# Weight quantisation in chunks of 352 columns beside earlier batches, an unrolled attention loop, and a reordered setup, in a fused cross-attention and feed-forward kernel

## The chip, the cores and the metric

One core of one Trainium2 chip. The metric is the device time of one execution in microseconds (us), the median of the runs shown. PE is TensorE's matmul, PEld its weight load, DVE is VectorE, ACT ScalarE, POOL GpSimd, SP the engine that issues most DMAs; a q behind an engine's name (ACTq) marks what its instruction queue issues.

## The reference

x is 32 batches of 100 tokens by 512, ctx 32 batches of 361 rows by 256. All inputs are f32.

1. q = headnorm(layernorm(x) Wq + bq), 16 heads of 32. The first 345 rows of ctx give k and v through Wk and Wv (k head-normed); the last 16 rows ("dca") give a second k and v through Wkv_dca. ctx = softmax(q k^T / sqrt(32)) v + softmax(q kd^T / sqrt(32)) vd, and x1 = x + ctx Wo + bo.
2. Feed-forward on t = layernorm(x1): out = x1 + bitlinear(silu(bitlinear(t, w1)) * bitlinear(t, w2), w3), hidden width 1408.

```python
def _act_quant(x):
    scale = 127.0 / jnp.clip(jnp.max(jnp.abs(x), axis=-1, keepdims=True), EPS)
    return jnp.clip(jnp.round(x * scale), -128, 127) / scale
def _weight_quant(w):
    scale = 1.0 / jnp.clip(jnp.mean(jnp.abs(w)), EPS)
    return jnp.clip(jnp.round(w * scale), -1, 1) / scale
```

bitlinear is an rms norm, _act_quant of it, and a product with _weight_quant of the weight: each weight becomes -1, 0 or 1 times one scale, and that scale needs the mean of |w| over the whole weight first.

## The kernel before, in words

**Order.** Every engine has its own program, written as one function per step and played in order; semaphores tie them together. Attention runs as 35 steps and more: a setup (lines 388 to 441 on SP, and the steps -3, -2 and -1 of each engine's body), then steps 0 to 34, in which batch b's scores stand beside the projections of batches b+1 and b+2 and the output of b-2. Steps 0 to 4 and 25 to 34 are written out; steps 5 to 24 are a hardware loop of two passes over ten steps (steps, line 340). Then 25 feed-forward tiles of 128 tokens, of which 16 are a loop of two passes over eight (tsteps).

**Attention in one step.** PE multiplies in f32 split into a high and a low part, three matmuls for one (product, line 636). Per batch there are three row chunks of k and v, four groups of four heads, and queries in tiles of 125 rows, which four of five batches project. For each group g: scores (line 769) into four banks Z; DVE's maxima of two heads at a time (row_max, line 1518), with a copy of the dca scores between the two (line 1513); ACT's exp of each head (softmax, line 1143); PE's transposes of the result into one bank PT (turn_p, line 779), of which ACT copies each before the next may be written (copy_pt, line 1157); PE's product with v (line 794). scores of the next group wait for all four exps. turn_d (line 802) writes a bank whose former content ACT's affine_k (line 1125) must have read. project_o and project_q are the long stretches of PE alone in a batch, 12 matmuls of 512 columns each.

**Setup.** SP issues the loads of Wkd, wk, yd, the first y and x, wq, Wvd, wv, wo and the second y, then waits for the dca values and keys, stores them to memory, waits for that, loads the block of batch 0 (load_dca) and only then loads x's second tile and the third y. On PE, step -2 projects k of batch 0, the dca keys 2 and 3, the dca values, the column sums of wq (sum_wq), and turns the dca keys; step -1 projects q of tile 0 (it waits for q_ready, Wq's low part), transposes x's second tile (line 691), and projects k and v further. DVE subtracts those sums and centres Wq (flatten, centre), centres the biases, and makes the low part of each weight (low_w, line 1395) from the high part that ACT makes (high_w, line 1061). DVE's step -2 ends with refine_dca and norm_dca; line 1423 spreads the value biases for fold_bias.

**Weights.** Each of w1, w2, w3 lies in HBM as 128 x 5632. They are read twice through two buffers RW: 12 pieces of 1408 columns for the sums of |w| in batches 1 and 2 (sum_piece, line 1039: ACT's Abs with accumulation), and 12 pieces again for quantising in batches 29 to 31, four a batch. One group rounds a piece on ACT (line 1047), DVE clips it between the next group's two maxima (line 1585), and behind that group's exps ACT writes the ternary result (line 1053), issues the load of the piece after next into the freed buffer (line 1035) and rounds the next. The feed-forward's first transpose waits for all pieces (f_quant).

```python
            def weight_pieces(b, g):
                ...
                for m in rounded_in_front(b, g):
                    ternary_piece(m)
                if pieces(TERNARY, b):
                    round_piece(pieces(TERNARY, b)[g])
```

ACT calls it at four places in a batch, each behind the last exp of group g; places are counted 1 to 4 here for g = 0 to 3.

**Feed-forward tile.** PE: gate and up products of t in three chunks of 512, 512 and 384 columns (ups), the transpose of the next tile's input, the transposes of the former tile's rounded z (turn_h, line 973), its product with w3 (down). ACT: silu of each gate chunk (swish), z rounded for the former tile (line 1317), copies of transposes, the square of the normed input (line 1299), and the square of all of z with its sum (square_z, line 1310). DVE: z of each chunk (hidden, line 1773), the next tile's norm, the largest |z| over 1408 columns (z_max, line 1780), the mean (means, line 1726), and the factors (lines 1732 to 1737), with two powers by POOL between. The rounding of z waits for these factors, so for sum and maximum over the whole row.

## Time and profile before

| | us |
|---|---|
| median of 3 runs | 1310.24 (1309.41 to 1313.18) |
| the profiled execution, its own time | 1306.65 |
| its span, first to last instruction | 1304.80 |
| PE busy in the span | 1165.5 (89%) |
| DVE busy | 972.7 (75%) |
| ACT busy | 932.7 (71%) |
| POOL busy | 737.6 (57%) |
| attention's first scores start at | 109.30 |
| the feed-forward's first transpose starts at | 1056.02 |

Starts are counted from the span's start. Each step is recognised by DVE's maximum of the dca scores (line 1522), which runs once in each batch's step, 32 times from 132.2 to 1019.1. Granted clock 1.00 is TensorE's 2.4 GHz, 0.5 its 1.2 GHz; means lie between.

### The profile page before, as it was taken

Reading aid. Unit: us, or ns where it says so; the run is one execution under the profiler, and the core shown is the slowest. Engines: PE = TensorE matmul, PEld = TensorE weight load, DVE = VectorE, ACT = ScalarE, POOL = GpSimd, SP = SyncE. Lnnn points to the kernel's source line nnn. Section 1 sums busy time; section 2 is a strip of 40 time slices with the busy share of each in tenths; the row PEclk is TensorE's granted clock in tenths of the full one; section 3 lists DMA queues with packets and bytes.
Section 4 is the critical chain, followed back from the end, with each engine's and each line's share of the span. In section 5 each row is a group of like instructions: output and inputs, shape, how many; then the busy total and the mean of one; then the engine's idle time right before and its main releaser. Section 6 shows DMA issues by size and latency. Waiting matters only on the chain.

```text
span 1304.8 us, 30302 instructions
## 1 busy us (share of the span) xinstructions
PE 1165.5 (89%) x10276; PEld 836.4 (64%) x10276; DVE 972.7 (75%) x1929; ACT 932.7 (71%) x2246; POOL 737.6 (57%) x518
## 2 busy tenths in 40 slices
PE   5538888999999999999999999999877659999997
PEld 2326666777777777777777777777655425555554
DVE  5727756888988897789888888888764257777774
ACT  1326878777877777778777887788888447777775
POOL 2337655778777786678777877777731022222221
PEclk8769979999999999999999999999987579999999
DMA  6022343111111111111121111211133011111110
GB/s 208 32 85 75 84 140 95 38 34 32 38 32 32 40 33 37 34 31 26 36 49 33 24 32 33 51 24 24 45 94 106 23 53 61 54 57 56 50 55 33
DMA packets 76270, 69.29 MB, mean 53 GB/s; under 512 B 47704, under 2 KB 55896, under 8 KB 76120
## 3 DMA queue, kind: packets, MB, share of 16 engines
q1 hardware_dynamic: 71608, 49.02, 13.8%
q10 hardware_dynamic: 4512, 18.36, 4.5%
q8 instruction: 84, 1.38, 0.5%
q14 instruction: 66, 0.54, 0.1%
HBM read 51.09 MB, written 16.25 MB: 52 GB/s over the span
## 4 chain that ended last, share of the span: by engine, by line
PE 64%; ACT 15%; issue 7%; DVE 6%; POOL 5%; DMA 2%; ACTq 1%; SPq 0%; DVEq 0%; POOLq 0%
PE PJ L642 27%; PE PT L779 9%; PE Z L769 5%; PE CTX L794 5%; ACT Pb L1143 3%; PE Z L960 3%; ACT ZQ L1317 3%; ACT Zsq L1310 3%; PE CTX L812 2%; PE PJ L726 2%; PE PJ L984 2%; PE PT L973 2%; POOL kr L504 2%; ACT PTs L1157 1%; ACT Tsq L1299 1%
## 5 line engine op out<-in xcount | busy, mean ns | idle before, releaser
L504 POOL TENSOR_TENSOR kr<-kvar,half 128x16 f32<-128x16 f32 (+1 forms) x96 | 314.0, 3271 | 81.8 <-DVE kvar L1485 74.3
L1143 ACT ACTIVATE Pb<-Z,nmax 100x345 f32<-100x345 f32 x512 | 277.7, 556 | 20.6 <-DVE SD L1513 15.8
L1518 DVE TENSOR_REDUCE nmax<-Z 100x2 f32<-100x690 f32 x256 | 220.0, 869 | 42.4 <-PE Z L769 42.4
L1157 ACT ACTIVATE PTs<-PT 128x400 f32<-128x400 f32 (+1 forms) x384 | 193.7, 504 | 75.8 <-PE PT L779 72.3
L779 PE MATMUL PT<-ident,Pb 100*128 100x100 f32 (+1 forms) x1536 | 211.0, 261 | 33.1 <-ACT PTs L1157 32.5
L779 PEld LDWEIGHTS PT<-ident,Pb 100*128 100x128 f32 (+1 forms) x1536 | 168.0, 151 | 87.0 <-issue 52.0
L960 PE MATMUL Z<-W,XQT 128*128 128x512 fp8e4 (+1 forms) x600 | 128.7, 365 | 1.6 <-issue 0.8
L1143 ACT ACTIVATION_READ_ACCUMULATOR Pb<-Z,nmax 100x1 f32 x512 | 109.2, 213 | 0.0
L504 POOL TENSOR_TENSOR qr<-qvar,half 125x16 f32<-125x16 f32 x26 | 78.5, 3018 | 46.6 <-DVE qvar L1467 46.6
L501 POOL TENSOR_TENSOR KT0low<-KF,KT0high 128x512 fp32r<-128x512 f32 (+1 forms) x48 | 57.9, 1206 | 71.0 <-DVE KT0high L1500 71.0
L960 PEld LDWEIGHTS Z<-W,XQT 128*128 128x128 bf16 x600 | 58.9, 98 | 60.5 <-issue 4.9
L794 PE MATMUL CTX<-PTs,V 128*32 128x100 f32 (+1 forms) x3072 | 96.8, 261 | 0.3 <-ACT PTs L1157 0.3
L501 POOL TENSOR_TENSOR KT1low<-KF,KT1high 128x512 fp32r<-128x512 f32 (+1 forms) x48 | 58.8, 1225 | 62.9 <-DVE KT1high L1500 62.9
L794 PEld LDWEIGHTS CTX<-PTs,V 128*32 128x32 f32 (+1 forms) x3072 | 67.3, 113 | 24.6 <-issue 18.8
L603 POOL TENSOR_TENSOR fs<-fs,ones_half 128x2 f32<-128x2 f32 (+1 forms) x27 | 18.4, 680 | 111.5 <-DVE fs L1726 111.5
L1773 DVE SCALAR_TENSOR_TENSOR WS<-Z,fs,SG 128x512 f32<-128x512 f32 (+1 forms) x75 | 52.8, 704 | 35.3 <-ACT SG L1329 30.4
L1478 DVE TENSOR_TENSOR Kb<-PJ,Bk 128x512 f32<-128x512 f32 (+1 forms) x96 | 65.6, 684 | 17.9 <-PE PJ L642 8.2
L504 POOL TENSOR_TENSOR fs<-fs,half 128x1 f32<-128x1 f32 (+1 forms) x52 | 32.0, 615 | 78.4 <-DVE fs L1749 78.4
L1125 ACT ACTIVATE KF<-PJ,norm 128x512 f32<-128x512 f32 (+1 forms) x96 | 71.9, 749 | 0.9 <-ACT RW L1039 0.9
L1483 DVE TENSOR_REDUCE kvar<-Ksq 128x16 f32<-128x512 f32 (+1 forms) x96 | 65.0, 677 | 5.7 <-ACT Ksq L1112 5.6
L984 PE MATMUL PJ<-W,HQT 128*128 128x512 fp8e4 x275 | 68.7, 384 | 0.3 <-ACT HQT L1338 0.3
L1112 ACT ACTIVATE Ksq<-Kb 128x512 f32<-128x512 f32 (+1 forms) x96 | 60.0, 625 | 11.4 <-DVE Kb L1478 10.9
(216 smaller groups left out, 2988.0 us busy)
## 6 DMA issues: line engine op xcount, KB each, us to landing
Yf<-yT SPq DMA_DIRECT2D x32, 361.0 KB, 3.5
XC<-x_scratch SPq DMA_DIRECT2D x25, 256.0 KB, 2.8
out<-OUT SPq DMA_DIRECT2D x25, 256.0 KB, 2.0
Xb<-x SPq DMA_DIRECT2D x25, 250.0 KB
x_scratch<-X SPq DMA_DIRECT2D x25, 250.0 KB
RW<-w1r ACTq DMA_DIRECT2D x8, 704.0 KB, 4.2
RW<-w2r ACTq DMA_DIRECT2D x8, 704.0 KB, 4.1
RW<-w3r ACTq DMA_DIRECT2D x8, 704.0 KB, 4.1
```

What stands on the lines that cost most here:

```text
L501: pool.tensor_tensor(dst, full, high.bitcast(F32), ALU.subtract).then_inc(ready, 1)
L504: pool.tensor_tensor(dst, src, half[0:rows, 0:n], ALU.pow).then_inc(ready, 1)
L642: mm = pe.matmul(out_, l, r, start=n == 0, stop=n == len(terms) - 1)
L779: mm = pe.transpose(PT[0:ROWS[c], j * S1:j * S1 + S1], Pb[0:S1, g % 2, j, c * P:c * P + ROWS[c]], ident[0:S1, 0:S1])
L794: mm = pe.matmul(CTX[HD * j:HD * j + HD, g * S1:g * S1 + S1], V[b[1] % 2][0:K, c, HD * h:HD * h + HD], PTs[CH * (g % 2) + c][0:K, j * S1:j ...
L960: mm = pe.matmul(bank_[:, 0:NCOL[n]], XQT[t[1] % 2][:, c * P:c * P + P], W12[w][:, c * HID + NOFF[n]:c * HID + NOFF[n] + NCOL[n]], start=c ...
L984: mm = pe.matmul(YB[:, :], HQT[:, k * P:k * P + P], W3[:, k * QD:k * QD + QD], start=k == 0, stop=k == HC - 1)
L1125: act.activation(KF[(b[1] + c) % 2][:, :, 0:R], src, ACT.Identity, bias=KB_, scale=KW).then_inc(kt_full, 1)
L1143: act.activation(Pb[0:S1, g % 2, j, :], S[j][0:S1, 0:MAIN], ACT.Exp, bias=nmax[:, h:h + 1], accum_out=rsum[b[1] % 2][:, h:h + 1]).then_inc ...
L1157: act.activation(PTs[CH * (g % 2) + c][0:ROWS[c], :], PT[0:ROWS[c], 0:GROUP * S1], ACT.Copy).then_inc(pt_copied, 1)
L1478: dve.tensor_tensor(Kb[c][0:R, :], bk_[0:R, :], Bk[0:R, :], ALU.add).then_inc(k_biased, 1)
L1518: dve.tensor_reduce(nmax[:, h:h + 2], Z[0:S1, 2 * i:2 * i + 2, 0:MAIN], X, ALU.max, negate=True).then_inc(s_max, 1)
```

## The change

- **Quantising.** The second reading of the weights goes in 48 chunks of 352 columns, four in each of the batches 8 to 19, at the same four places. Batches 29 to 31 have none. The sums keep their 12 pieces.
- **Unrolled.** steps writes out all 35 steps; the feed-forward's loop stays.
- **Setup.** x's second tile is loaded before the second y, the third y before the stores of the dca keys. Bk's load goes on the queue of the norms, ahead of ACT's wait for wk, and DVE waits for it alone. PE projects dca keys 2 and 3 before the transpose of x's first tile and sums wq behind it; dca keys are turned after all dca values. DVE flattens and centres Wq in the middle of step -2 and makes its low part there, centres Bq between the dca norms, and makes Wv's low part first in step -1; the spread of value biases follows the q bias. ACT's high parts of Wv, Wo and Wq move into step -2.
- **Feed-forward.** Squares and maxima of z are taken by chunk, each behind its chunk, into zsum and zmax; one DVE sum over three (before the mean) and one maximum over three follow.

The semaphores' counts follow (z_squared and z_largest count by chunk, dk_log is folded into dk_rstd). The diff, cut to its core:

```diff
+CHUNK = 352
+CHUNKS = 3 * QC * HID // CHUNK
...
+        zmax, zsum = (sb(n, [P, 2, 3]) for n in ("zmax", "zsum"))
...
-            for k in range(5):
-                body((0, k))
-            with eng.Fori(0, 2) as i:
-                for k in range(5, 15):
-                    body((i, k))
-            for k in range(25, BATCH + 3):
+            for k in range(BATCH + 3):
                 body((0, k))
...
-        TERNARY = {BATCH - 3: range(0, 4), BATCH - 2: range(4, 8), BATCH - 1: range(8, 12)}
+        TERNARY = {8 + k: range(NG * k, NG * k + NG) for k in range(CHUNKS // NG)}
...
+            load_x((0, 1))
             load_y((0, 1))
 
             sp.wait_ge(dv_copied, DT)
             sp.dma_start(vd_dram.rearrange("(t p) n -> p t n", p=P), VD[:, :, :]).then_inc(d_stored, 16)
+            load_y((0, 2))
             for part, ready in ((0, dkt_high), (1, dkt_low)):
                 sp.wait_ge(ready, DT)
                 sp.dma_start(kd_dram[part].bitcast(F32).rearrange("(g p) n -> p g n", p=P), KDT[part][:, :, :].bitcast(F32)).then_inc(d_stored, 16)
             sp.wait_ge(d_stored, 48)
             load_dca((0, 0))
-            load_x((0, 1))
-            load_y((0, 2))
             sp.wait_ge(o_ready, 1)
...
                 if live(next2):
                     freed((query(next1), q_biased, tile_num(tile(next1)) + 1), (live(b), v_copied, CH * num(b) + 3), (live(next1), kt_full, CH * num(next1) + 1))
                     project_k(next2, 0, B)
+                    if at(b, -2):
+                        for t in (2, 3):
+                            project_dca_k(t)
...
                 if query(next2):
                     freed((live(next2), k_biased, CH * num(next2) + 1))
                     turn_x(tile(next2), B)
+                    if at(b, -2):
+                        sum_wq()
...
                     project_k(next2, 1, A)
                     if at(b, -2):
-                        for t in (2, 3):
-                            project_dca_k(t)
                         project_dca_v(0)
-                        sum_wq()
...
                     project_k(next2, 2, B)
                     if at(b, -2):
-                        turn_dca(0)
-                        turn_dca(1)
                         for t in (1, 2, 3):
                             project_dca_v(t)
-                        turn_dca(2)
-                        turn_dca(3)
+                        for t in range(DT):
+                            turn_dca(t)
...
-            pe.wait_ge(f_quant, 12)
+            pe.wait_ge(f_quant, CHUNKS)
...
                 act.dma_start(norm[HD * j:HD * j + HD, :], norms).then_inc(norm_loaded, 16)
+            load_bias(Bk, bk, norm_loaded)
             act.wait_ge(wk_loaded, 16)
-            for dst, src in ((Bk, bk), (Bq, bq), (Bo, bo)):
+            for dst, src in ((Bq, bq), (Bo, bo)):
                 load_bias(dst, src, bias_loaded)
             for i, src in enumerate((bv, bvd)):
                 act.dma_start(bvT[:, i, :], src).then_inc(bias_loaded, 16)
...
-                n, c = divmod(m % 12, 4)
-                act.dma_start(RW[m % 2][:, :], raw[n][:, c * HID:c * HID + HID]).then_inc(f_loaded[m % 2], 16)
+                n, c = divmod(m, 4) if m < 12 else divmod(m - 12, CHUNKS // 3)
+                w = HID if m < 12 else CHUNK
+                act.dma_start(RW[m % 2][:, 0:w], raw[n][:, c * w:c * w + w]).then_inc(f_loaded[m % 2], 16)
...
-                act.activation(RW[m % 2][:, :], RW[m % 2][:, :], ACT.Copy, bias=MAGIC,
-                               scale=wscale[:, q // 4:q // 4 + 1]).then_inc(f_rounded, 1)
+                act.activation(RW[m % 2][:, 0:CHUNK], RW[m % 2][:, 0:CHUNK], ACT.Copy, bias=MAGIC,
+                               scale=wscale[:, q * 3 // CHUNKS:q * 3 // CHUNKS + 1]).then_inc(f_rounded, 1)
 
             def ternary_piece(q):
-                n, c = divmod(q, 4)
+                n, c = divmod(q, CHUNKS // 3)
                 act.wait_ge(f_clipped, q + 1)
-                act.activation(ternary[n][:, c * HID:c * HID + HID], RW[q % 2][:, :], ACT.Copy, bias=-MAGIC,
+                act.activation(ternary[n][:, c * CHUNK:c * CHUNK + CHUNK], RW[q % 2][:, 0:CHUNK], ACT.Copy, bias=-MAGIC,
                                saturate=False).then_inc(f_quant, 1)
-                if q + 2 < 12:
+                if q + 2 < CHUNKS:
                     act.wait_ge(f_quant, q + 1)
                     load_piece(12 + q + 2)
...
                     if at(b, 0):
                         for t in (1, 2, 3):
                             copy_dca_v(t)
-                        high_w(Wq, wqf, wq_centred, 2, wq_high)
-                        high_w(Wv, wvf, wv_loaded, 16, wv_high)
...
                     square_k(next1, 0)
                     if at(b, -1):
                         square_dca(1)
+                        high_w(Wv, wvf, wv_loaded, 16, wv_high)
                 if query(next1):
                     high_x(tile(next1), A)
+                    if at(b, -1):
+                        high_w(Wo, wof, wo_loaded, 16, wo_high)
...
                 if live(b):
                     copy_v(b, 0, A)
-                    if at(b, 0):
-                        high_w(Wo, wof, wo_loaded, 16, wo_high)
...
                 if live(next1):
                     square_k(next1, 1)
                     if at(b, -1):
                         square_dca(2)
+                        high_w(Wq, wqf, wq_centred, 2, wq_high)
                         square_dca(3)
+                        copy_dca_v(0)
                         rsqrt_dca()
-                        copy_dca_v(0)
...
-            def square_z(t):
+            def square_z(t, n):
                 k = t[1] % 4
-                act.wait_ge(z_done, 3 * tnum(t) + 3)
-                act.activation(Zsq, WS[:, k % 2, :], ACT.Square, scale=HID ** -0.5, accum_out=z_factor(t, SQUARES)).then_inc(z_squared, 1)
+                act.wait_ge(z_done, 3 * tnum(t) + n + 1)
+                r = slice(NOFF[n], NOFF[n] + NCOL[n])
+                act.activation(Zsq[:, r], WS[:, k % 2, r], ACT.Square, scale=HID ** -0.5, accum_out=zsum[:, k % 2, n:n + 1]).then_inc(z_squared, 1)
...
+                square_z(t, 0)
                 swish(t, 2)
+                square_z(t, 1)
                 if projects:
                     h_copy(prev, 2)
                 if prepares:
                     square_t(n)
-                square_z(t)
+                square_z(t, 2)
...
-                    w = RW[q % 2][:, :]
+                    w = RW[q % 2][:, 0:CHUNK]
                     dve.tensor_scalar(w, w, MAGIC - 1.0, MAGIC + 1.0, ALU.max, ALU.min).then_inc(f_clipped, 1)
...
                 if live(next1):
                     high_k(next1, 0)
                     var_k(next1, 2)
-                    if at(b, -1):
-                        centre_bias(Bq, 3)
-                        spread_bias_v()
                     norm_k(next1, 1)
                     if at(b, -1):
-                        low_w(Wq, wqf, wq_high, q_ready)
+                        low_w(Wv, wvf, wv_high, v_ready)
...
                     if at(b, -2):
                         low_w(Wk, wkf, wk_high, k_ready)
-                        dve.wait_ge(bias_loaded, 16 * 5)
+                        dve.wait_ge(norm_loaded, 16 * 6)
                         centre_bias(Bk, 1)
...
                 if query(next1):
                     bias_q(tile(next1), B)
+                    if at(b, -1):
+                        spread_bias_v()
...
                 if live(next1):
                     norm_k(next1, 2)
-                    if at(b, -1):
-                        low_w(Wv, wvf, wv_high, v_ready)
                 if live(next2):
                     bias_k(next2, 0, B)
                     if at(b, -2):
-                        dve.wait_ge(norm_loaded, 16 * 5)
                         centre_bias(Bkd, 2)
...
                 if live(next2):
                     norm_k(next2, 0)
                     if at(b, -2):
-                        var_dca(2)
+                        flatten(wqf[:, :, :])
+                        centre(wqf[:, :, :], QC, wq_centred, 2)
                     var_k(next2, 1)
                     if at(b, -2):
+                        var_dca(2)
+                        low_w(Wq, wqf, wq_high, q_ready)
                         var_dca(3)
-                        dve.wait_ge(wq_loaded, 16)
-                        flatten(wqf[:, :, :])
                     if at(b, -1):
                         low_w(Wo, wof, wo_high, o_ready)
...
@@ -1696,7 +1696,8 @@
                         refine_dca()
                         norm_dca(0)
                         norm_dca(1)
-                        centre(wqf[:, :, :], QC, wq_centred, 2)
+                        dve.wait_ge(bias_loaded, 16 * 4)
+                        centre_bias(Bq, 3)
                         norm_dca(2)
                         norm_dca(3)
...
-                    dve.wait_ge(z_squared, tnum(e) - 1)
+                    z = shift(e, -2)
+                    dve.wait_ge(z_squared, 3 * tnum(z) + 3)
+                    dve.tensor_reduce(z_factor(z, SQUARES), zsum[:, z[1] % 2, :], X, ALU.add).then_inc(z_summed, 1)
+                    dve.wait_ge(z_summed, tnum(z) + 1)
                 dve.tensor_scalar(factor(e, MEAN), factor(e, SQUARES), RMS_EPS, None, ALU.add).then_inc(mean_done, 1)
...
-            def z_max(t):
-                T, k = tnum(t), t[1] % 4
-                dve.wait_ge(z_done, 3 * T + 3)
-                dve.tensor_reduce(z_factor(t, LARGEST), WS[:, k % 2, :], X, ALU.max, apply_absolute_value=True).then_inc(z_largest, 1)
+            def z_max(t, n):
+                T, k = tnum(t), t[1] % 2
+                dve.wait_ge(z_done, 3 * T + n + 1)
+                dve.tensor_reduce(zmax[:, k, n:n + 1], WS[:, k, NOFF[n]:NOFF[n] + NCOL[n]], X, ALU.max, apply_absolute_value=True).then_inc(z_largest, 1)
+
+            def z_max_all(t):
+                T, k = tnum(t), t[1] % 2
+                dve.wait_ge(z_largest, 4 * T + 3)
+                dve.tensor_reduce(z_factor(t, LARGEST), zmax[:, k, :], X, ALU.max).then_inc(z_largest, 1)
...
+                z_max(t, 0)
                 hidden(t, 1)
                 if prepares:
                     t_moments(n)
+                z_max(t, 1)
                 hidden(t, 2)
                 if prepares:
                     t_norm(n)
-                z_max(t)
+                z_max(t, 2)
                 if prepares:
                     t_max(n)
+                z_max_all(t)
                 means(n)
```

## Rows read from the trace of the kernel before

**Rows 1.** The page's slices: busy tenths of PE in 40 equal slices of the span.

```profile
PE   5538888999999999999999999999877659999997
```

**Rows 2.** Windows: length, busy PE, PEld, DVE, ACT, POOL; PE clock, DMA share, GB/s.

```profile
168.98:206.63 37.65, 30.20 (x271) 22.75 (x270) 20.82 (x45) 29.22 (x70) 22.02 (x12) 0.86 0.43 128
343.02:425.48 82.46, 81.98 (x845) 63.77 (x844) 69.01 (x142) 64.22 (x178) 61.28 (x35) 1.00 0.15 36
478.76:565.97 87.21, 82.95 (x845) 63.67 (x844) 69.82 (x142) 64.34 (x178) 60.78 (x35) 1.00 0.14 35
594.15:729.86 135.71, 134.97 (x1400) 104.95 (x1399) 115.20 (x233) 106.64 (x293) 104.59 (x58) 1.00 0.15 35
701.66:729.86 28.20, 28.20 (x288) 22.00 (x287) 23.11 (x50) 21.61 (x60) 22.03 (x13) 1.00 0.15 36
916.64:951.65 35.01, 29.41 (x286) 22.58 (x285) 25.95 (x53) 28.01 (x65) 22.03 (x12) 0.96 0.24 65
951.65:985.78 34.13, 25.62 (x256) 18.78 (x254) 20.59 (x40) 28.39 (x58) 13.67 (x9) 0.89 0.29 91
985.78:1019.12 33.34, 25.18 (x224) 18.11 (x224) 14.72 (x28) 25.94 (x56) 2.18 (x2) 0.66 0.31 98
1019.12:1056.02 36.90, 18.28 (x130) 13.51 (x131) 9.55 (x25) 10.39 (x22) 3.14 (x6) 0.59 0.15 48
1061.00:1290.00 229.00, 219.20 (x1207) 120.01 (x1205) 174.69 (x356) 170.81 (x287) 55.35 (x119) 1.00 0.15 50
```

**Rows 3.** Timeline of PE, setup: start, length, instruction [idle before <- what ended it].

```profile
22.89 1.09 PE L691 MATMUL PJ<-ident,Xb 125*128 125x125 f32 x4 [4.74 <-DVE Kb L1478]
...
62.29 0.76 PE L642 MATMUL PJ<-Wqhigh,XNThigh 128*125 128x512 f32 x1 [12.60 <-DVE Wqlow L1395]
...
91.41 1.06 PE L691 MATMUL PJ<-ident,Xb 125*128 125x125 f32 x4 [21.17 <-DMA Xb<-x]
...
109.30 0.63 PE L769 MATMUL Z<-KT0high,QThigh 32*100 32x362 f32 x4 [3.07 <-issue]
```

**Rows 4.** Timelines of DVE and of SP's DMA issues, setup.

```profile
20.49 0.69 DVE L1378 TENSOR_REDUCE cmean<-Bk 128x16 f32<-128x512 f32 x1 [4.13 <-DMA bvT<-bvd]
...
59.86 2.28 DVE L1395 TENSOR_TENSOR Wqlow<-wqf,Wqhigh 128x2048 fp32r<-128x2048 f32 x1
...
86.39 0.49 SPq L398 DMA_DIRECT2D Xb<-x  x1
```

**Rows 5.** Timeline of ACT around the first whole weight pieces, batch 29.

```profile
927.85 1.49 ACT L1047 ACTIVATE RW<-RW,wscale 128x1408 f32<-128x1408 f32 x1
...
943.90 1.41 ACT L1053 ACTIVATE W<-RW 128x1408 fp8e4<-128x1408 f32 x1
945.33 0.40 ACTq L1035 DMA_DIRECT2D RW<-w1r  x1
945.83 1.47 ACT L1047 ACTIVATE RW<-RW,wscale 128x1408 f32<-128x1408 f32 x1 [0.53 <-ACT W L1053]
947.21 0.48 ACT L1157 ACTIVATE PTs<-PT 89x400 f32<-89x400 f32 x1
```

**Rows 6.** Timeline of PE: its waits after pieces on ACT, batches 1 and 29.

```profile
155.42 0.54 PE L779 MATMUL PT<-ident,Pb 100*128 100x100 f32 x4 [0.52 <-ACT PTs L1157]
...
930.06 0.39 PE L802 MATMUL PJ<-ident,DE 100*128 100x100 f32 x2 [0.74 <-ACT KF L1125]
...
939.20 0.53 PE L779 MATMUL PT<-ident,Pb 100*128 100x100 f32 x4 [1.80 <-ACT PTs L1157]
...
947.83 0.53 PE L779 MATMUL PT<-ident,Pb 100*128 100x100 f32 x4 [2.99 <-ACT PTs L1157]
```

**Rows 7.** Timelines of ACT, DVE and PE in one feed-forward tile.

```profile
1150.85 0.62 ACT L1299 ACTIVATE Tsq<-TN 128x512 f32<-128x512 f32 x1
...
1151.46 1.36 ACT L1310 ACTIVATE Zsq<-WS 128x1408 f32<-128x1408 f32 x1
...
1153.02 0.17 DVE L1726 TENSOR_SCALAR fs<-fs 128x2 f32<-128x2 f32 x1 [0.43 <-ACT Zsq L1310]
...
1156.24 0.66 PE L973 MATMUL PT<-ident,ZQ 128*128 128x128 f32 x4 [0.32 <-ACT ZQ L1317]
```

More of the change, by code:

```diff
@@ L1831, in _ @@
             last = (0, NT - 1)
-            dve.wait_ge(z_largest, NT)
+            dve.wait_ge(z_largest, 4 * NT)
             factors((0, NT + 1))
```

18 lines of the change are left out of this document (9 added, 9 removed).

## The prediction

> **What bounds the kernel now.** I read the page's slices first, then a table of windows cut by batch, then timelines. The slices [rows 1] show TensorE (PE) nearly always busy except in three places: the first eighth, a dent near two thirds, and the dent where attention hands over to the feed-forward. Batches are cut where VectorE (DVE) starts its line 1522, once in each step. An ordinary batch, the one from 701.66 [rows 2], lasts 28.20 us with PE busy all 28.20 and ScalarE (ACT) 21.61; five in a row take 135.71, a mean of 27.14, PE busy 134.97 and ACT 106.64. So PE sets the pace there and ACT has some 6 us to spare in a batch. Four things break this.
>
> - Setup. PE stands 4.74, 12.60 and 21.17 us before three of its steps [rows 3]: for the biased K of batch 0, for Wq's low part, and for the second tile of x.
> - The steps in which ACT handles whole weight pieces. A batch with sums takes 37.65, the three with ternary pieces 35.01, 34.13 and 33.34, and the stretch up to the first feed-forward transpose 36.90 [rows 2].
> - The seam of the loop. The three batches from 478.76 take 87.21; the same three of the first pass, from 343.02, take 82.46 [rows 2]. That is 4.75.
> - The feed-forward: PE is busy 219.20 of 229.00 [rows 2]. A tile is 50 matmuls (24, 4, 11 and 11), so the window's x1207 are 24.1 tiles of 9.5 us, with 0.41 idle in each; 0.32 of it is the wait for the rounded z [rows 7].
>
> The profiled execution took 1306.65 (span 1304.80 and 1.85 around it); the median of the runs, 1310.24, is 3.6 above it. The sum below is made against 1306.65.
>
> **Setup.** PE waits 21.17 for the second x tile because its load is issued at 86.39 [rows 4], behind SP's waits for the stored dca keys and eight loads of dca values. The change puts it before the second load of y, ahead of every such wait. The first wait: DVE stands 4.13 for the last of the small bias loads, at 20.49 [rows 4]; the change waits for Bk alone, issued before ACT's wait for wk, and PE's 4.74 should go with it. The 12.60 ends with Wq's low part, 2.28 at 59.86 [rows 4]. Before it stood the last square of K, held back on ACT by the copies of Wq and Wv, and on DVE Bq's centring and the spread value bias. Now the centred Wq, its copy and its low part come one step earlier; the spread goes behind the q bias. Together the waits are 38.5. What comes back: in the earlier step the dca norms now queue behind Wq's low part and Bq's centring, some 4 us of DVE work that used to lie in the later one (2.28 and about as much again; an estimate). And what is late next is the low part of Y of batch 1: DVE makes its high part only after a norm and Wv's low part, GpSimd after two low parts of dca keys; I put PE's wait for it at 5. So 38.5 - 4 - 5 = 29 to 30; I take **-29**. Wo's copy on ACT also moves ahead, and the four keys' matmuls of dca before the transpose of x; they fill time in which PE stood, and cost nothing unless the first wait stays. Wv's copy on ACT now stands before that of x's first tile and Wo's before the second square of K, each behind a wait for its load; a late load would hold all of that, which the lower bound covers. The second load of y after next is issued ahead of the key dumps: it holds SP until GpSimd's y_low, before the dca low parts which those dumps need anyway. Bounds: 17 (only the 21.17 goes, less 4) and 38.5. The 3.07 before the first scores [rows 3] I leave.
>
> **Seam.** Without the loop the excess of 4.75 goes. Unrolled code is fetched anew, but so was that of the first pass, whose three batches kept 82.46 [rows 2]. Bounds 0 and 4.75; I take **-4.7**, since the two stretches differ in nothing else.
>
> **End of attention.** The pieces leave the last three batches and the tail. The first goes back from 35.01 to 28.20: 6.8. In the second PE is busy 25.62 at a granted clock of 0.89, about 23 at full clock; with some ACT wait 24, so 10. In the third PE would need 25.18 x 0.66 = 16.6, ACT 25.94 less four pieces (4 x 2.88) = 14.4; neither bounds it, the chain from scores to maximum to exp to scores does. Between 16.6 and 28.2 I take 21, nearer to PE's: 12.3. In the tail of 36.90 the last 3.3 of pieces go, and some of what half clock costs (0.59 granted): 6. Sum **-35**. Bounds 24 (three times 6.8 and 3.3) and 45.
>
> **What the chunks cost in batches 8 to 19.** There are four in a batch, each at a place where a piece stood, behind the last exp of a head group. A whole piece takes ACT from 943.90 to 947.21: ternary 1.41, a load issue of 0.40 with its wait, round 1.47 [rows 5], 3.31 in all. ACT's squares take 0.62 for 512 columns and 1.36 for 1408 [rows 7], 0.83 ns a column, so 1056 columns fewer save 0.87 in each pass: 3.31 - 1.74 = 1.57 remains, since issue and wait stay whole. PE shows what it absorbs [rows 6]. At the first place the lone round of 1.49 (927.85 [rows 5]) made PE stand 0.74: 0.75 is hidden, so 1.57 leaves 0.8. At the third, 3.31 made it stand 2.99: 1.57 leaves 1.25. At the second, a sum piece of 1408 columns left 0.52, 1.80 came from 3.31, so 1.5 hides; at the fourth project_o lies between. That is 2.1. Two batches in five have less PE work; and over five batches ACT would have 106.64 + 20 x 1.57 = 138 in 135.71, so some more must show: 2.3 a batch, 12 batches, **+28**. Bounds: 0.8 a batch, 10; nothing hidden, 6.3 a batch, 75. On DVE the clip of 352 columns stands between two row maxima; ACT's exps of the first pair cover it, and a late clip would hold the third exp of that group. The loads are a quarter as long and issued a whole group before their use; 12 issues become 48, which is in the 0.40.
>
> **Feed-forward.** The chain is last hidden piece, square of z 1.36, DVE's mean (which waits 0.43 for it [rows 7]), roots, factors, rounding, PE. Squaring only the last 384 columns saves 0.85. The first chunk's square, 0.6, now stands before the last swish and delays the hidden piece by that; one small DVE sum is added before the mean, one small maximum behind the chunk maxima. That gains 0.3 at most of the 0.41 idle. 25 tiles at 0.3: **-7**. Bounds -10 (no idle left) and +5 (0.2 a tile lost).
>
> **Sum:** -29 - 4.7 - 35 + 28 - 7 = -47.7, so 1306.65 becomes 1259; with 3.6 for the median **1262**.
>
> **Rivals.**
> - *The next wait takes the setup's place*: PE moves from x's tile to Y's low part or to Wq. For it: DVE and GpSimd work in order, and every step moved stays on DVE. All of the 21.17 then comes back: 38.5 - 4 - 21 = 14 remains, and the time is 1277. Chance 0.14.
> - *The chunks hide*: PE's waits merge with its waits for DVE, and ACT catches up while PE projects. For it: ACT's 6 us; against it: the 0.74 behind a lone round. 1262 - 28 = 1234. Chance 0.10.
> - *The clock falls in batches 8 to 19.* In the batch from 168.98 PE ran at 0.86 granted, the 2.4 GHz level mixed with the 1.2 GHz level, with 7.4 us of PE idle in it (37.65 - 30.20). The same mean in the chunk batches makes 27.14 / 0.86, 4.4 more each, 53 in all: 1315. Against it: the seam's 87.21, with 4.3 of PE idle, kept 1.00 [rows 2], and my stalls are about 1 us. The Trainium skill (TensorE: Matmul & The Clock Gate, A second HAM failure mode: psum-queue depth-cycling) tells of a kernel whose short, frequent PE idle times alone made its clock swing between the two levels, which speaks against this change; by it the time would be the 1315. The seam's row does not bear it out. Chance 0.06.
> - *Slower: ACT becomes the bound.* Place: behind the last exp of each group in batches 8 to 19. Price: what the batch with six sums shows, 37.65 - 28.20 = 9.4 each, 113 in place of 28: 1347. It decides from the point where a chunk costs more than the 76 gained elsewhere, 6.3 a batch, that is when the load issue, the wait for the clip and the wait for the load each show in full. Chance 0.06.
>
> **How the numbers follow.** The forecast has 0.64. Its own spread is 9 for the chunks, 6 each for the setup and the end, 4 for the feed-forward, together some 13. The range takes in the first rival and most of the second: 1238 to 1292. A measurement of this kernel tells 0.3%, 4 us, from no change. Slower holds the last rival and about half of the clock's: 0.09. Same: 0.03. Faster: 0.88.
>
> **What would show it.** Right: the second x tile issued before 20 us and the first scores near 80 instead of 109.30; no 12.60; batches 8 to 19 near 29.5 on average at clock 1.00, with stalls of about 1 us before PE's lines 802 and 779; the last three batches near 28, 24 and 21; feed-forward tiles near 9.2; no seam. Wrong: a PE wait of over 10 us left in the setup, chunk batches over 33, or granted clock below 1.00 in them; feed-forward tiles above 9.5.

## The result, and the profile after

The changed kernel takes **1268.23 us** (median of 4 runs, 1266.71 to 1269.90) where the kernel before takes 1310.89 beside it: a ratio of 0.9675 with a 95% interval of 0.9659 to 0.9691. The forecast was 1262 in a range of 1238 to 1292. The profiled execution took 1267.11 with a span of 1265.2, so the spans differ by 39.6. Where that comes from:

| part | forecast | measured | from |
|---|---|---|---|
| setup, to the first dca maximum | -29 | -26.4 | 132.15 to 105.78 |
| seam of the loop | -4.7 | -4.7 | 87.21 against 82.46 before [rows 2]; measured by itself below |
| chunks in batches 8 to 19 | +28 | +31.8 | 385.7 against 358.6 - 4.7 |
| end of attention | -35 | -30.5 | 354.4 to 323.9 |
| feed-forward | -7 | -10.0 | 248.8 to 238.8 |

The chunks' stretch runs from the eighth of the dca maxima to the 21st, 316.84 to 702.53; the end runs from there to the feed-forward's first transpose at 1026.41. The parts sum to 39.8; between the first maximum and the eighth 0.2 came back. So the piece of the change that gives it its name, quantising in chunks beside earlier batches, gave 30.5 and took 31.8.

The page's slices after, busy tenths of PE and granted clock of PE, where [rows 1] had a first eighth with fives and a dent near two thirds:

```profile
PE   5588789999999899998999999999999759999998
...
PEclk9789889999999999999999999999999679999999
```

The 3 in the third slice is now an 8, of the one dent, 87765, a 7 and a 5 are left (attention's tail), and two lone eights stand where the chunks are.

Windows after, with the columns of [rows 2]: the setup from PE's first work to the first scores, the batches with the sums, four microseconds among them, one chunk batch, the next one, which has no output product (project_o), five chunk batches, the whole chunk stretch, and the last four parts of attention.

```profile
10.84:82.16 71.32, 51.83 (x160) 28.79 (x160) 57.39 (x86) 30.44 (x44) 33.80 (x20) 0.86 0.34 115
...
105.78:180.01 74.23, 59.16 (x543) 44.73 (x542) 44.59 (x91) 58.06 (x139) 43.99 (x24) 0.87 0.38 114
...
120.00:124.00 4.00, 4.00 (x36) 3.09 (x37) 2.12 (x4) 3.29 (x10) 1.06 (x1) 0.57 0.44 166
...
405.92:436.79 30.87, 28.76 (x288) 22.14 (x287) 25.34 (x53) 25.13 (x68) 22.12 (x12) 1.00 0.22 57
436.79:465.83 29.04, 25.55 (x270) 19.37 (x269) 23.29 (x49) 24.12 (x65) 23.13 (x12) 1.00 0.18 43
...
405.92:555.50 149.58, 137.78 (x1400) 105.65 (x1399) 121.86 (x252) 123.67 (x333) 105.93 (x57) 1.00 0.22 55
...
316.84:702.53 385.69, 358.55 (x3641) 275.43 (x3640) 316.12 (x652) 318.23 (x858) 273.05 (x148) 1.00 0.21 53
...
917.43:945.44 28.01, 28.01 (x288) 21.95 (x287) 22.85 (x50) 21.42 (x60) 21.98 (x12) 1.00 0.10 19
945.44:970.42 24.98, 23.36 (x260) 17.09 (x259) 17.13 (x36) 17.99 (x52) 13.43 (x10) 1.00 0.05 11
970.42:995.21 24.79, 21.14 (x222) 15.65 (x221) 11.31 (x24) 15.77 (x49) 2.18 (x2) 0.77 0.07 21
995.21:1026.41 31.20, 15.20 (x131) 11.03 (x129) 8.66 (x24) 5.92 (x18) 3.14 (x6) 0.72 0.17 56
```

A chunk batch lasts 30.87 where the ordinary one of [rows 2] lasts 28.20, with the same 288 matmuls. ACT is busy 25.13 of the 30.87, so it is no bound by its sum. Five chunk batches take 149.58, with ACT busy 123.67, against 135.71 before [rows 2]: 2.8 more each. The last three batches, 28.01, 24.98 and 24.79, answer to 35.01, 34.13 and 33.34.

Timelines of PE and of SP's DMA issues after, in the setup, in one batch with sums, in one chunk batch and at the start of the next; [rows 3, 4, 6] are their counterparts:

```profile
10.19 4.75 SPq L396 DMA_DIRECT2D Xb<-x  x1
...
30.34 0.63 PE L724 MATMUL PJ<-ident,Kb 128*128 128x128 f32 x4 [1.70 <-DVE Kb L1493]
...
40.24 3.78 PE L662 MATMUL CTX<-Wvd,Yd 128*128 128x512 f32 x4 [5.81 <-ACT VD L1078]
...
45.41 3.63 PE L662 MATMUL PT<-Wvd,Yd 128*128 128x512 f32 x4 [1.38 <-ACT VD L1078]
...
50.32 1.26 PE L668 MATMUL Z<-ident,DK 128*128 128x128 f32 x8 [0.42 <-DVE DK L1421]
...
61.48 0.77 PE L640 MATMUL PJ<-Wkhigh,Y1high 128*128 128x512 f32 x1 [6.69 <-POOL Y1low L499]
...
82.16 0.41 PE L767 MATMUL Z<-KT0high,QThigh 32*100 32x362 f32 x4 [1.45 <-issue]
...
119.44 0.39 PE L800 MATMUL PJ<-ident,DE 100*128 100x100 f32 x2 [3.19 <-ACT KF L1125]
...
419.43 0.39 PE L800 MATMUL PJ<-ident,DE 100*128 100x100 f32 x2 [0.82 <-ACT KF L1125]
...
433.81 0.54 PE L777 MATMUL PT<-ident,Pb 100*128 100x100 f32 x4 [1.19 <-ACT PTs L1157]
...
439.71 0.58 PE L777 MATMUL PT<-ident,Pb 100*89 100x100 f32 x4 [0.89 <-ACT PTs L1157]
```

The load of x's second tile is issued at 10.19 and nothing waits for it; the waits of 4.74, 12.60 and 21.17 are gone. In their place stand waits for the copies of the dca values (5.81 and 1.38), for the low part of batch 1's Y (6.69), and 1.70 for a normed K. In the chunk batch from 405.92 the two waits shown (419.43 and 433.81) are all that the view lists; the batch behind it adds one of 0.89 behind place 4.

The timeline of ACT after, first in the setup, then at the first place of that chunk batch; ACTq is what its instruction queue issues, here the load of the next chunk:

```profile
37.30 1.91 ACT L1061 ACTIVATE Wqhigh<-wqf 128x2048 fp32r<-128x2048 f32 x1 [8.20 <-DVE wqf L1383]
39.12 0.58 ACT L1066 ACTIVATE VD<-Z 128x512 f32<-128x512 f32 x1
39.60 0.59 ACT L1078 ACTIVATE VD<-CTX 128x512 f32<-128x512 f32 x1
...
417.14 0.52 ACT L1053 ACTIVATE W<-RW 128x352 fp8e4<-128x352 f32 x1
417.68 0.33 ACTq L1035 DMA_DIRECT2D RW<-w1r  x1
418.12 0.59 ACT L1047 ACTIVATE RW<-RW,wscale 128x352 f32<-128x352 f32 x1 [0.47 <-ACT W L1053]
418.62 0.76 ACT L1125 ACTIVATE KF<-PJ,norm 128x512 f32<-128x512 f32 x1
```

A chunk holds ACT from 417.14 to 418.62, 1.48, against 3.31 for a whole piece [rows 5]. The copy of Wq at 37.30 had waited 8.20 for DVE's centring, and the copies of the dca values, for which PE waits 5.81, stand behind it, with one square of 0.58 between.

Timelines of DVE and ACT after, in a feed-forward tile, where [rows 7] had one square of 1.36:

```profile
1153.24 0.62 DVE L1777 SCALAR_TENSOR_TENSOR WS<-Z,fs,SG 128x384 f32<-128x384 f32 x1 [0.68 <-ACT SG L1330]
...
1155.68 0.16 DVE L1728 TENSOR_REDUCE fs<-zsum 128x1 f32<-128x3 f32 x1 [0.25 <-ACT Zsq L1311]
...
1154.97 0.51 ACT L1311 ACTIVATE Zsq<-WS 128x384 f32<-128x384 f32 x1
```

The last square takes 0.51 in place of 1.36, and the sum before the mean waits 0.25 for it. From 1040 to 1255 PE waits 0.6 in all for a rounded z; the mean on DVE (line 1730, before 1726) comes every 9.0 us, where it came every 9.4; one step in each kernel is 0.3 longer.

### The profile page after: what moved, and what is told of

It reads as the page before. It is cut to its first block, busy times and chain, and to the rows that moved or that the text cites. A ratio compares the mean times of both kernels' runs of the same rounds, so it can differ in the third digit from the quotient of the medians.

```text
span 1265.2 us, 28891 instructions
## 1 busy us (share of the span) xinstructions
PE 1157.3 (91%) x10276; PEld 830.8 (66%) x10276; DVE 987.4 (78%) x2065; ACT 953.2 (75%) x2418; POOL 743.4 (59%) x518
## 4 chain that ended last, share of the span: by engine, by line
PE 58%; ACT 21%; issue 7%; DVE 7%; POOL 4%; ACTq 1%; DMA 1%; DVEq 0%; SPq 0%; POOLq 0%
PE PJ L640 25%; PE PT L777 8%; ACT Pb L1143 7%; PE Z L958 5%; PE Z L767 4%; ACT PTs L1157 4%; PE CTX L792 4%; PE PJ L982 3%; POOL kr L502 2%; PE CTX L810 2%; PE PJ L724 1%; ACTq L1035 1%; ACT KF L1125 1%; PE PT L971 1%; ACT W L1053 1%
## 5 line engine op out<-in xcount | busy, mean ns | idle before, releaser
L502 POOL TENSOR_TENSOR kr<-kvar,half 128x16 f32<-128x16 f32 (+1 forms) x96 | 317.3, 3305 | 76.5 <-DVE kvar L1488 69.0
L502 POOL TENSOR_TENSOR qr<-qvar,half 125x16 f32<-125x16 f32 x26 | 77.0, 2963 | 41.5 <-DVE qvar L1470 41.4
L1777 DVE SCALAR_TENSOR_TENSOR WS<-Z,fs,SG 128x512 f32<-128x512 f32 (+1 forms) x75 | 52.7, 702 | 19.5 <-ACT SG L1330 18.1
L1493 DVE TENSOR_TENSOR Kb<-Kb,kr 128x512 f32<-128x512 f32 (+1 forms) x96 | 65.4, 682 | 1.0 <-POOL kr L502 1.0
```

The source lines that it names most:

```text
L502: pool.tensor_tensor(dst, src, half[0:rows, 0:n], ALU.pow).then_inc(ready, 1)
```

## The experiments

The theory, A: the gain is the sum of three independent parts (setup, feed-forward, seam), and moving the quantising is worth about nothing, because a chunk costs its stretch on ACT less what its place hides, and two of the four places hide little. The rivals are said in each expectation. The kernel before ran beside each group on the same chip: 1308.45 for the first four, 1309.64 for the next four, 1308.98 for the last four; each kernel was timed in 4 runs, the fourth one in 10.

### What the moved quantising is worth

Edit, in the changed kernel:

```diff
-CHUNK = 352
+CHUNK = 1408
-        TERNARY = {8 + k: range(NG * k, NG * k + NG) for k in range(CHUNKS // NG)}
+        TERNARY = {BATCH - 3: range(0, 4), BATCH - 2: range(4, 8), BATCH - 1: range(8, 12)}
```

> The changed kernel, but with the 12 whole pieces of 1408 columns back in batches 29 to 31; setup, unrolled loop and feed-forward stay changed. Theory A (the move is worth next to nothing: batches 8 to 19 pay about 31.8 us in the changed kernel, and the end of attention gains 30.5): 1268.2 - 31.8 + 30.5 = 1267, within 3 us of the changed kernel; batches 8 to 19 back at 27.1 us each, batches 29 to 31 at about 35, 34 and 33. Theory B (the chunks ride beside other work, and the end's gain is the heart of the change): 1268 + 30 = 1298.

Measured: 1267.10, ratio 0.9679 (0.9657 to 0.9701), and the changed kernel's ratio lies in this interval. Windows of this kernel, the stretch that answers to 316.84:702.53 above, and the first of the three batches with whole pieces:

```profile
316.44:669.99 353.55, 351.81 (x3641) 273.63 (x3640) 297.78 (x604) 278.23 (x762) 270.44 (x148) 1.00 0.15 35
884.93:921.75 36.82, 31.37 (x287) 24.12 (x286) 25.72 (x52) 28.41 (x65) 22.04 (x12) 0.91 0.21 59
```

The same 3641 matmuls take 353.55 without chunks and 385.69 with them. PE is idle 1.74 in the one and 27.14 in the other, which is 25.4 of the 32.1; the other 6.7 lie inside its busy time, 358.55 against 351.81. At the end this kernel gives that back: its first batch with pieces takes 36.82 for 28.01, and from that batch's start to the feed-forward's first transpose (at 1026.95) it takes 142.0, where the changed kernel takes 109.0. The two halves of the move are real and cancel.

### The three other parts by themselves

The setup's reorder with the loop, the whole pieces at the end, and the squares and maxima of z over the whole row:

```diff
-CHUNK = 352
+CHUNK = 1408
-            for k in range(BATCH + 3):
+            for k in range(5):
                 body((0, k))
+            with eng.Fori(0, 2) as i:
+                for k in range(5, 15):
+                    body((i, k))
+            for k in range(25, BATCH + 3):
+                body((0, k))
...
-            def square_z(t, n):
+            def square_z(t):
...
-            def z_max(t, n):
+            def z_max(t):
...
```

> The kernel before with the setup's changes alone. Theory A (parts add up; the setup gave 26.4 us up to DVE's first maximum of dca scores): 1310.9 - 26.4 = 1284.5, first scores near 82 us. Theory B (part of the gain in the setup came from unrolled code or is paid back when batch 0 starts earlier): 1295 or more.

Measured: 1281.64, ratio 0.9799 (0.9774 to 0.9824), 26.8 less than before; the first dca maximum came at 104.74.

The feed-forward's squares and maxima by chunk alone, put into the kernel before:

```diff
-            def square_z(t):
+            def square_z(t, n):
...
-            def z_max(t):
+            def z_max(t, n):
...
+            def z_max_all(t):
...
```

> The kernel before with squares and maxima of z by chunk alone. Theory A (the chain from the last hidden piece to the rounded z bound the tile; 0.39 us less in each of 25 tiles): 1310.9 - 10 = 1301, tiles of 9.01 us, no wait of PE for the rounded z. Theory B (the gain needs the rest of the change): 1308 or more.

Measured: 1299.96, ratio 0.9924 (0.9897 to 0.9951), 8.5 less; tiles of 9.01.

The unrolled loop alone, put into the kernel before:

```diff
-            for k in range(5):
-                body((0, k))
-            with eng.Fori(0, 2) as i:
-                for k in range(5, 15):
-                    body((i, k))
-            for k in range(25, BATCH + 3):
+            for k in range(BATCH + 3):
                 body((0, k))
```

> The kernel before with all 35 attention steps written out, nothing else. Theory A (only the seam of the loop goes): 1310.9 - 4.7 = 1306.2, the three batches at the old seam 82.5 us. Theory B (fetching new code costs elsewhere): 1310 or more.

Measured: 1303.18, ratio 0.9963 (0.9950 to 0.9976), 5.3 less. The window of this kernel over the three batches that held the seam:

```profile
480.22:562.48 82.26, 82.04 (x845) 63.77 (x844) 68.66 (x141) 64.30 (x178) 61.10 (x34) 1.00 0.15 36
```

82.26 where the seam's batches took 87.21 and those of the first pass 82.46 [rows 2]: the seam is gone, and these batches show nothing in its place. The three parts sum to 26.8 + 8.5 + 5.3 = 40.6; together with the pieces left at the end they made 1308.45 - 1267.10 = 41.4. They add up.

### Which places cost, and what a chunk costs there

The 48 chunks in batches 5 to 28, two in each, at places 2 and 4 only (ternary in front of the next round, as before), and then the same at places 1 and 3:

```diff
-        TERNARY = {8 + k: range(NG * k, NG * k + NG) for k in range(CHUNKS // NG)}
+        SLOTS = [(5 + k // 2, (1, 3)[k % 2]) for k in range(CHUNKS)]
+        SLOTS.append((SLOTS[-1][0] + 1, (1, 3)[0]))
...
-                for m in rounded_in_front(b, g):
+                for m in ternary_at(b, g):
                     ternary_piece(m)
-                if pieces(TERNARY, b):
-                    round_piece(pieces(TERNARY, b)[g])
+                for m in rounded_at(b, g):
+                    round_piece(m)
```

Here (1, 3) are the groups g behind whose exps places 2 and 4 stand; the other kernel has (0, 2).

> The changed kernel with its 48 chunks at the second and fourth place of batches 5 to 28 only, two a batch. Theory A (a chunk costs what its 1.48 us on ACT exceed the slack of its place, and these two places hide about 1.5): batches 5 to 28 back near 27.1 to 27.5, so 1268 - 30 = 1238 to 1245. Theory B (ACT's whole occupancy counts, wherever it stands): the 31.8 us stay, 1268. Theory C (each place has slack only because the other places made PE wait first): in between, near 1255.

> The changed kernel with its 48 chunks at the first and third place of batches 5 to 28 only. Theory A: 24 batches pay what 12 paid, 2 x 31.8, so 1268 + 32 = 1300, with PE waits of 0.8 and 1.2 us in each. Theory B (ACT's occupancy counts): 1268.

Measured: 1245.61 at places 2 and 4 (ratio 0.9516, 0.9495 to 0.9537), 1291.28 at places 1 and 3 (0.9863, 0.9846 to 0.9880). Windows of the kernel with chunks at places 2 and 4: a batch with all its 288 matmuls (a query batch below), the next one, which has no output product (project_o), and four microseconds of that; then PE's wait in front of these four:

```profile
400.06:428.47 28.41, 28.38 (x288) 22.04 (x287) 24.04 (x52) 23.36 (x64) 22.03 (x13) 1.00 0.20 50
428.47:456.62 28.15, 26.72 (x270) 20.45 (x269) 21.38 (x46) 22.44 (x61) 22.06 (x13) 0.94 0.15 34
431.80:435.80 4.00, 4.00 (x12) 3.10 (x11) 1.66 (x3) 1.35 (x5) 4.00 (x2) 0.57 0.03 7
...
431.38 0.58 PE L784 MATMUL PT<-ident,Pb 100*89 100x100 f32 x4 [0.89 <-ACT PTs L1164]
```

Timeline of PE with the chunks at places 1 and 3, the two waits that the view lists in one batch:

```profile
425.62 0.39 PE L807 MATMUL PJ<-ident,DE 100*128 100x100 f32 x2 [0.82 <-ACT KF L1132]
...
439.79 0.54 PE L784 MATMUL PT<-ident,Pb 100*128 100x100 f32 x4 [1.16 <-ACT PTs L1164]
```

The same chunk of 1.48 on ACT costs a query batch 28.41 - 28.20 = 0.2 for two at places 2 and 4, and 30.65 - 28.20 = 2.45 for two at places 1 and 3, whose waits, 0.82 and 1.16, are those of the changed kernel, 0.82 and 1.19. Behind place 1 ACT's next instruction is the affine copy of K that PE's turn_d needs, behind place 3 a copy of PT that the next transposes need. Behind place 4 stands a copy of PT too, but PE has the 12 matmuls of project_o to do first. One batch in five has none: there PE waits 0.89, and in the batch shown the granted clock then fell, to a mean of 0.57 over four microseconds. Five batches (400.06 to 539.12) take 139.06 for 135.71 [rows 2], and 2.7 of the 3.35 more lie in that batch and the one behind it; the next such pair, at full clock, costs 1.1. So places 2 and 4 do not hide everything, which is also why 1245.61 lies a little above the 1238 to 1245 expected. Places 1 and 3 came out 9 us below the 1300 expected: the price of a batch was taken too high there. A query batch pays 2.45, but the two in five with fewer matmuls (one without project_o, one without project_q) take 27.7 and 27.6, and the five together 147.3, 2.3 a batch over the 135.71 of [rows 2].

### The load behind the rounding

ACT's queue issues the load of the chunk after next between the ternary and the rounding, and the rounding starts 0.47 behind the ternary. The issue is put behind the rounding:

```diff
                                saturate=False).then_inc(f_quant, 1)
+
+            def load_next(q):
                 if q + 2 < CHUNKS:
                     act.wait_ge(f_quant, q + 1)
                     load_piece(12 + q + 2)
...
                     round_piece(pieces(TERNARY, b)[g])
+                for m in rounded_in_front(b, g):
+                    load_next(m)
```

ACT's wait for the ternary's end (f_quant), which stands in front of the issue, moves with it.

> The changed kernel with the load of the chunk after next issued behind the next chunk's round instead of before it, so that ACT does not stand for it: a chunk's stretch on ACT falls from 1.48 to about 1.0 us. Theory A (stalls at places 1 and 3 shrink by the 0.47 each): 12 x 2 x 0.47 = 11, so 1257. Theory B (the stalls come from the passes' columns or from the clip on DVE, not from the issue): 1266 or more.

Measured: 1252.67, ratio 0.9567 (0.9547 to 0.9588), 14 below what the changed kernel's ratio gives on that chip (0.9675 x 1309.64 = 1267.1), and 4 below the 1257 expected. Timelines of ACT and PE of this kernel, at the first and the third place:

```profile
410.81 0.52 ACT L1053 ACTIVATE W<-RW 128x352 fp8e4<-128x352 f32 x1
411.20 0.61 ACT L1047 ACTIVATE RW<-RW,wscale 128x352 f32<-128x352 f32 x1
411.36 0.33 ACTq L1035 DMA_DIRECT2D RW<-w1r  x1
411.80 0.78 ACT L1127 ACTIVATE KF<-PJ,norm 128x512 f32<-128x512 f32 x1
...
412.63 0.39 PE L800 MATMUL PJ<-ident,DE 100*128 100x100 f32 x2 [0.34 <-ACT KF L1127]
...
426.24 0.54 PE L777 MATMUL PT<-ident,Pb 100*128 100x100 f32 x4 [0.62 <-ACT PTs L1159]
```

The rounding follows the ternary at once, the issue of 0.33 runs beside it, and the affine copy starts 0.99 behind the ternary's start instead of 1.48. PE's waits fall by 0.48 and 0.57, as much as ACT's stretch did: at these places a chunk's cost follows its length on ACT one for one. How much of the gain is the issue and how much the wait that moved with it was not separated. The chunks' stretch of batches shrinks to 370.48 (314.42 to 684.90), 15.2 shorter.

Both edits together, the chunks at places 2 and 4 and the load behind the rounding:

> Both: chunks at places 2 and 4 of batches 5 to 28, load issued behind the round. Theory A: 1236 to 1242, a few us or nothing below the one with places alone, since there is little left to hide. Theory B: 1257.

Measured: 1235.42, ratio 0.9427 (0.9409 to 0.9445). Window of five of its chunk batches:

```profile
398.77:534.92 136.15, 134.94 (x1400) 104.96 (x1399) 116.15 (x243) 115.30 (x313) 104.57 (x58) 1.00 0.19 47
```

136.15, against 135.71 without any weight work [rows 2]: 0.4 over ten chunks. Now the quantising is all but hidden, and the move is worth what its end gives: from the 1267.10 with the pieces at the end to 1235.42 is some 32.

### The feed-forward's two halves, and the load of x

In the changed kernel, the squares over the whole row again (maxima by chunk), and then the maximum over the whole row (squares by chunk):

```diff
-            def square_z(t, n):
+            def square_z(t):
...
```

> The changed kernel with z squared in one pass of 1408 columns again, maxima still by chunk. Theory A (the mean waits for the square, so the square alone carries the gain of 10): the tile goes back to about 9.4 us, 1278. Theory B (the maxima carry it): about 1268.

```diff
-            def z_max(t, n):
+            def z_max(t):
...
```

> The changed kernel with the largest |z| taken in one pass of 1408 columns again, squares still by chunk. Theory A (either one late holds the factors: the whole maximum of 1.61 us and the next tile's of 0.68 stand on DVE ahead of the mean): the gain of 10 is lost here too, about 1278, tiles 9.4. Theory B (the square alone carries the gain): 1268 to 1270.

Measured: 1277.66 (ratio 0.9760, 0.9744 to 0.9777) and 1282.43 (0.9795, 0.9779 to 0.9811). Groups of DVE's lines in the feed-forward, of the kernel with whole squares; the last column is the idle time in front and what ended it:

```profile
L1724 DVE TENSOR_SCALAR fs<-fs 128x2 f32<-128x2 f32 x22 | 3.7, 169 | 31.5 <-ACT Zsq L1310 31.5
```

The same view of the kernel with the whole maximum:

```profile
L1777 DVE SCALAR_TENSOR_TENSOR WS<-Z,fs,SG 128x512 f32<-128x512 f32 (+1 forms) x64 | 45.1, 705 | 40.3 <-ACT SG L1330 39.7 <-PE Z L958 0.6
L1784 DVE TENSOR_REDUCE fs<-WS 128x1 f32<-128x1408 f32 x21 | 33.8, 1611 | 0.0
```

With whole squares DVE has its maximum early and then stands 31.5 / 22 = 1.4 in each tile for ACT's square; the tile is 9.40, as before the change. With the whole maximum DVE stands 39.7 / 21 = 1.9 a tile for silus, in front of which ACT now has its early squares (before the change it was 25.4 / 22 = 1.2 a tile; the changed kernel fills that time with the maxima by chunk, and stands 0.68 in the tile shown), and then takes 1.61 for the maximum behind the last hidden piece; the tile is 9.67, slower than before the change, which I had not expected. Square (1.36) and maximum (1.61) were two arms in front of the same factors: cutting one gives nothing, cutting both gives 0.4 a tile.

x's second tile loaded late again, the rest as changed:

```diff
-            load_x((0, 1))
             load_y((0, 1))
...
             load_dca((0, 0))
+            load_x((0, 1))
```

> The changed kernel with the load of x's second tile back behind the stores of the dca keys and the loads of batch 0's dca block. Theory A (this load is the largest part of the setup's gain): it is issued near 75 us instead of 9, PE waits 12 to 18 for it, 1280 to 1286. Theory B (the wait before Wq's low part was the larger, and the keys are now stored early enough): up to 1275.

Measured: 1283.04, ratio 0.9801 (0.9784 to 0.9817); the first dca maximum comes at 120.99, 15.2 later. Timeline of PE of this kernel:

```profile
82.40 1.07 PE L689 MATMUL PJ<-ident,Xb 125*128 125x125 f32 x4 [17.96 <-DMA Xb<-x]
```

Of the setup's 26.4, 15 go when that one line goes back and the rest of the reorder stays; 11 are left. The load moved alone was not tried.

### The same cure for the sums

The batches with the six sums were left as they were by the change: 74.23 for two. Here the 12 sums go one to each of places 2 and 4 of batches 1 to 6, and 24 chunks of 704 columns follow at places 2 and 4 of batches 9 to 20, load behind the rounding:

```diff
-CHUNK = 352
+CHUNK = 704
-        SUMS = {1: range(0, 6), 2: range(6, 12)}
-        WEIGHED = (0, 3)
+        SUMS = {b: range(2 * b - 2, 2 * b) for b in range(1, 7)}
+        WEIGHED = (0, 7)
...
-            SUMMED = ((0, 1), (2,), (3, 4), (5,))
+            SUMMED = ((), (0,), (), (1,))
...
```

> Both rules of the places taken further: the 12 sum pieces go one at a place, to places 2 and 4 of batches 1 to 6; quantising in 24 chunks of 704 columns at places 2 and 4 of batches 9 to 20, load behind the round. Theory A (places 2 and 4 hide about 1.5 us; a sum piece takes 2.0): the batches 1 and 2 lose their 18 us and six batches pay about 1 each, so 1235.4 - 12 = 1223, with full clock from batch 1 on. Theory B (ACT's occupancy counts): 1235 to 1250.

Measured: **1224.98**, ratio 0.9350 (0.9334 to 0.9365), the fastest of all. Windows of this kernel, the two batches that had the sums and a later one with sums:

```profile
105.15:161.59 56.44, 52.58 (x545) 40.30 (x543) 44.53 (x92) 46.33 (x122) 43.70 (x24) 0.97 0.22 57
187.72:216.62 28.90, 28.37 (x288) 22.02 (x287) 23.06 (x50) 24.33 (x64) 22.00 (x12) 1.00 0.32 90
```

56.44 for 74.23, and 0.7 more in each batch that now carries two sums. The chunks of 704 cost 0.2 in a query batch (28.41), as those of 352 did with the load in front, and five such batches (384.07 to 523.30) take 139.23, 3.5 more than the 135.71 of [rows 2].

## Why the prediction was right, and where its terms were off

**Setup, -29 for -26.4.** Steps that held: the x load is issued at 10.19, all three waits are gone, the wait for batch 1's Y low part came, at 6.69 for 5, and the first scores start at 82.16 for "near 80". The step that failed is "some 4 us of DVE work" that comes back, the dca norms behind Wq's low part. PE's wait for these norms was one that I had not listed, and it fell instead of growing: 3.68 before, 0.42 after (at 50.32). Timeline of PE before:

```profile
41.01 1.97 PE L670 MATMUL Z<-ident,DK 128*128 128x128 f32 x8 [3.68 <-DVE DK L1418]
```

What came back is PE's wait for the copies of the dca values, 5.81 + 1.38, and 1.70 for K. I had looked for a late load in front of the copies of Wv and Wo on ACT, and had not asked what stands behind the copy of Wq: it waits 8.20 for DVE's centring, and the dca values' copies stand in ACT's queue behind it. Against that I left out waits that went too: those 3.3, and 1.6 of the 3.07 before the first scores. PE's idle time between its first work and its first scores is 71.32 - 51.83 = 19.5. That the setup as a whole still came near its size is luck: the 8.9 of waits that I had not seen are about the 4 that did not come back and the 4.9 that went too. That the copy's place is the cause is read from the order of ACT's instructions; another place was not tried, nor was the low part of Y. For the first wait, of 4.74, DVE now waits for Bk and for the five loads issued ahead of it (Bkd and the norms; norm_loaded, 16 x 6), not for Bk alone as I wrote; it went all the same.

**Seam, -4.7.** Held: by itself 87.21 - 82.26 = 4.95 in the three batches, 5.3 in the whole.

**End, -35 for -30.5.** The first two batches came to 28.0 and 25.0 for 28.2 and 24, the tail to 31.2 for 30.9. The third was the error: 24.79 for 21. I had taken PE's work at full clock as the nearer end of 16.6 to 28.2; in the window PE is busy 21.14 at a granted clock of 0.77, not 16.6 at 1.00. The clock that I saw falling in [rows 2] under the pieces falls there without them too, and where it falls differs by kernel. Windows of the kernel with chunks at places 2 and 4 and the load behind the rounding, the same batch and the tail:

```profile
939.28:960.71 21.43, 17.27 (x224) 12.56 (x222) 11.27 (x25) 15.73 (x50) 2.18 (x2) 1.00 0.08 25
960.71:995.45 34.74, 18.67 (x126) 13.78 (x127) 8.75 (x24) 5.77 (x17) 3.14 (x6) 0.61 0.16 50
```

Here the batch kept full clock and took 21.43, close to the forecast, and the tail ran at 0.61 and took 34.74. Batch and tail together are 56.0 in the changed kernel and 56.2 in this one, against the 52 forecast. I had counted a batch at full clock and a faster tail as well, and the two kernels show one or the other. Why the clock falls later here stays open.

**Chunks, +28 for +31.8.** The mechanism held in four batches of five, in its places and its sizes: the forecast had waits of 0.8 and 1.25 at the first and third place and none at the others, at clock 1.00; the rows show 0.82 and 1.19. In the fifth there is no project_o behind place 4, and PE waits 0.89 there, which I had at nothing. What was mis-sized is the rest, "some more must show": 2.3 a batch against 2.65 (31.8 / 12). The waits explain 2.0 of a query batch's 2.67; most of the rest, 28.76 - 28.20 = 0.56, lies inside what the view counts as PE busy. What makes these matmuls longer stays open. My 1.57 for a chunk on ACT was 1.48, and in it I took the load's issue as a fixed 0.40; the run with the load behind the rounding shows that 0.49 of the stretch was order.

**Feed-forward, -7 for -10.** "0.3 at most" was too low: a tile gained 0.4, about all that it had idle. I followed the square alone and never priced the maximum over 1408 columns. By the runs with one half each, my reason, the shorter last square, is worth nothing without the other; that the forecast still came within 3 is luck.

**Rivals.** That the next wait takes all of the setup's place, that the chunks hide and that ACT becomes the bound did not come: the times that went with them were 1277, 1234 and 1347. That the chunks could hide was right of two places out of four, and of the fourth place only in four batches of five. Nor did the clock fall in the changed kernel's chunks: their stretch, with 27.14 of PE idle, shows 1.00. By the Trainium skill (TensorE: Matmul & The Clock Gate, A second HAM failure mode: psum-queue depth-cycling) frequent short idle times of PE alone made the clock of a kernel swing; two waits of about 1 us in every batch did not do so here. Beside the sums it fell behind a longer one: a wait of 3.19 ended at 119.44, and the window 120.00:124.00 shows 0.57, mostly the 1.2 GHz level. The length of a wait does not tell by itself: with the chunks at places 2 and 4 the clock fell once, to 0.57 over 431.80:435.80, behind a wait of 0.89, and the changed kernel kept 1.00 behind the same wait (439.71, in the window from 436.79). What makes the difference stays open.

## What to carry to other kernels

Side work on an engine that has time to spare costs its stretch less what the next instruction behind it can wait: look up, place by place, whose result stands next in that queue and how late its reader is, and fill the places that hide before cutting the work finer. Here small chunks at four places in each batch cost as much as whole pieces at the end, and the same chunks at two places, with the load behind the rounding, cost almost nothing. Look at every kind of batch: place 4 hides behind project_o, and hides less in the batch that has none. When an engine waits for two results of equal length, shorten both or neither.

## What the runs showed of the hardware

A DMA issue on ACT's queue, with the wait in front of it, took more than its 0.33: in front of the rounding, the rounding started 0.47 behind the ternary's end; behind it, the issue ran beside it, and 48 such moves gave 14 us. Writing out 20 steps of attention instead of a loop of two passes over ten cost nothing: 82.26 for three batches against 82.46 in the loop's first pass, where one jump had cost some 4.7.
